# Two scatters of rows in flight at a time in the cross attention of a decoder layer

### What is the reference?

```python
x = x + _L0_attn_ref(_layernorm(x), Wq, Wk, Wv, Wo, bo, rel_pos_bias)          # x: (4, 512, 256)
x = x + _L0_xattn_ref(_layernorm(x), ctx_1024, ...)                            # ctx: (4, 1601, 256), 16 heads of 16
x = x + _L0_ffn_ref(_layernorm(x), classifier_weight, score_bias, gate_up, down)

# in _L0_ffn_ref
logits = x @ classifier_weight.T
scores = jax.nn.softmax(logits, axis=-1)
_, topk_idx = jax.lax.top_k(scores + e_score_correction_bias[None, :], K)      # K = 6 of 40
topk_w = jnp.take_along_axis(scores, topk_idx, axis=1) * SCALE
w_full = jnp.zeros((T, E_T)).at[jnp.arange(T)[:, None], topk_idx].add(topk_w)
out0 = x * w_full[:, E_R:].sum(axis=-1, keepdims=True)
# for each of the 32 routed experts: out + w_e * (silu(gate) * up @ Wd.T)
```

### Which lines change?

Two semaphores take the place of one, the sends count on them in turn, and from the third on a send first waits until the one two before it has landed. The stage's end waits for both.

```diff
+    IN_FLIGHT = 2
...
-        sent = sem("sent")
+        sent = [sem(f"sent{i}") for i in range(IN_FLIGHT)]
...
-                sp.wait_ge(sent, 16 * ROUTED * TT * TOP_K)
+                for landed in sent:
+                    sp.wait_ge(landed, 16 * ROUTED * TT * TOP_K // IN_FLIGHT)
...
                     if n % (TT * TOP_K) == 0:
                         pool.wait_ge(row_ready, t // TT + 1)
+                    if n >= IN_FLIGHT:
+                        pool.wait_ge(sent[n % IN_FLIGHT], 16 * (n // IN_FLIGHT))
                     pool.indirect_dma_start(
                         out=rows, out_offset=bass.IndirectOffsetOnAxis(ap=place_i[:, t, k:k + 1], axis=0),
-                        in_=packed[:, t, :], in_offset=None).then_inc(sent, 16)
+                        in_=packed[:, t, :], in_offset=None).then_inc(sent[n % IN_FLIGHT], 16)
```

### What does the profiler show before the change?

One profiled execution on the slowest core, in us unless ns is written; L12 is line 12 of the kernel. 1 busy time (PEld: TensorE's weight loads), 2 busy tenths in 40 slices (PEclk: granted clock), 3 DMA queues, 4 the chain that ended last, 5 costly groups with the idle time before them and its releaser, 6 DMA issues. The chain is left out here.

```text
span 1484.7 us, 26921 instructions
## 1 busy us (share of the span) xinstructions
PE 1227.2 (83%) x8180; PEld 723.8 (49%) x8180; DVE 780.5 (53%) x2634; ACT 825.8 (56%) x1678; POOL 720.7 (49%) x798
## 2 busy tenths in 40 slices
PE   6999999999998559998999999985657129999950
PEld 4666767766765444332433333321211128888840
DVE  6675575576453683622451353353210438888858
ACT  5665465466462246697679778964456015555420
POOL 2775566576473133550554165034353165555545
PEclk9999999999999889999999999986779559999985
DMA  7965576565352310100110001022221765555547
GB/s 255 346 234 193 180 246 212 177 234 178 137 198 89 119 44 16 31 15 2 46 30 15 23 24 32 1 96 77 71 75 42 304 233 162 168 169 166 165 175 304
DMA packets 148182, 196.22 MB, mean 132 GB/s; under 512 B 13088, under 2 KB 134576, under 8 KB 147008
## 3 DMA queue, kind: packets, MB, share of 16 engines
q1 hardware_dynamic: 137280, 164.08, 33.1%
q0 software_dynamic: 10752, 30.26, 5.8%
HBM read 71.59 MB, written 122.70 MB: 131 GB/s over the span
## 5 line engine op out<-in xcount | busy, mean ns | idle before, releaser
L1345 ACT ACTIVATE xa_probs<-xa_banks 128x1024 f32<-128x1024 f32 (+1 forms) x416 | 403.8, 1045 | 164.3 <-PE xa_banks L1198 106.1
L327 POOL TENSOR_SCALAR sa_probs<-sa_probs,sa_recip 128x128 f32<-128x128 f32 (+3 forms) x256 | 274.9, 1087 | 176.3 <-DVE sa_recip L581 176.1
L1213 PE MATMUL xa_banks<-xa_probs,xa_v_one 128*17 128x512 f32 (+1 forms) x1664 | 229.4, 622 | 7.2 <-ACT xa_q_aug L1293 4.5
L460 ACT ACTIVATE sa_probs<-sa_probs,sa_neg_max 128x128 f32<-128x128 f32 (+3 forms) x256 | 141.9, 555 | 148.2 <-DVE sa_neg_max L518 148.1
L1198 PE MATMUL xa_banks<-xa_q_aug,xa_k_aug 32*128 32x512 f32 (+1 forms) x1664 | 161.2, 460 | 64.7 <-issue 31.0
L1867 POOL DMA_INDIRECT parts<-mo_y,mo_dest x128 | 122.7, 959 | 95.5 <-DVE mo_dest L2118 87.3
L1198 PEld LDWEIGHTS xa_banks<-xa_q_aug,xa_k_aug 32*128 32x128 f32 (+1 forms) x1664 | 65.0, 188 | 165.5 <-ACT xa_probs L1345 101.8
L518 DVE CUSTOM_DVE_ANT_0 sa_probs<-sa_ps,sa_toeplitz 128x128 f32<-128x128 f32 (+3 forms) x256 | 115.4, 487 | 38.3 <-PE sa_ps L390 35.5
L1924 PE MATMUL mo_banks<-mo_w_all,mo_xs_t 128*128 x512 | 134.1, 385 | 0.0
L578 DVE COPY sa_pt<-sa_ptr 128x128 f32<-128x128 f32 (+3 forms) x128 | 62.7, 490 | 104.1 <-PE sa_ptr L401 103.9
L401 PE MATMUL sa_ptr<-sa_ident,sa_probs 128*128 128x128 f32 x640 | 94.5, 275 | 6.7 <-ACT sa_pt L483 3.5
(11 more groups left out here) (308 smaller groups left out, 2397.8 us busy)
## 6 DMA issues: line engine op xcount, KB each, us to landing
rows<-sa_blank SPq DMA_DIRECT2D x128, 548.0 KB, 3.5
mo_xs<-rows SPq DMA_DIRECT2D x128, 137.0 KB
parts<-sa_blank SPq DMA_DIRECT2D x96, 128.0 KB, 3.6
mo_w_all<-parts SPq DMA_DIRECT2D x16, 768.0 KB, 15.3
mo_w_all<-in_gate_up_p SPq DMA_DIRECT2D x4, 2048.0 KB
xa_raw<-in_ctx_t SPq DMA_DIRECT2D x24, 256.0 KB, 2.8
sa_toeplitz<-extended_bias SPq DMA_DIRECT2D x8, 512.0 KB, 7.4
mo_w_all<-in_down_p SPq DMA_DIRECT2D x4, 1024.0 KB
```

The lines of the kernel that those rows point to most:

```text
L327: pool.tensor_scalar(probs[:, t % SLOTS, 0:w], probs[:, t % SLOTS, 0:w], recip[:, col:col + 1], None, ALU.mult).then_inc(probs_ready, 1)
L460: act.activation(probs[:, t % SLOTS, 0:w], probs[:, t % SLOTS, 0:w], ACT.Exp, bias=neg_max[:, i:i + 1], scale=-1.0, accum_out=sums[:, i:i ...
L1213: last = pe.matmul(banks[32 * i:32 * i + XD + 1, 6 + group % 2, :], v_one[b % 2][0:m, c, 4 * g + i, :], probs[0:m, (2 * j + i // 2) % RING ...
L1345: act.activation(probs[0:m, n % RING, :, :], banks[0:m, 2 * (n % 3):2 * (n % 3) + 2, :], ACT.Exp).then_inc(probs_ready, 1)
```

### What were the times without the change?

| | |
|---|---|
| median of three runs | 1490.8 us (1488.61 to 1490.86) |
| the profiled execution, its span | 1486.58 us, 1484.7 us |
| busy: PE, ScalarE, VectorE, GpSimd | 83%, 56%, 53%, 49% of the span |
| scatters of the change (L1010), GpSimd | 72, 972.1 to 1138.5 us, median 960 ns |
| idle ahead of them between two in a row | 0.30 us |
| stores of blank rows in 128 KB pieces, issue to landing | 3.6 us |
| ScalarE's idle, 960 to 1200 us, releaser "remote" | 52.5 us in 9 waits, longest 13.9 us |

### What did the forecast say?

The prediction took GpSimd, with 72 scatters at 1.9 us or 137 us, to set the end of the cross attention's last batch. Of some 45 us lost about 17 would come back, for 1474 us, range 1448 to 1500.

### What happened to the run time?

The kernel now needs 2.9% less time.

The kernel with the change takes 1447.38 us (median of four runs, 1442.08 to 1449.08), the kernel before 1490.83 us beside it: a ratio of 0.9706, 95% interval 0.9684 to 0.9729, or 43.4 us less. The profiled execution took 1446.78 us, its span is 1444.9 us.

What follows compares the result with a forecast made beforehand.

Steps and rivals of the forecast that it cites:

- the bursts of scatters slow ScalarE and TensorE: Last batch of the cross attention: ScalarE ends 9 and 7 activations under scatters, 22 when quiet; some 45 us lost.
- instruction fetches are what is held up: Last batch of the cross attention: scatters issued back to back hold up instruction fetches; ScalarE waits 8.9 us for an unplaced releaser.
- the pace is what matters: Cross attention's scatters: a slower pace, about 1.9 us a scatter instead of 1.27, may be enough against the stalls.
- the 1.7 us between scatters in the experts' stage is slow enough: Experts: scatters every 1.7 us, paced by VectorE, leave TensorE at nine tenths and more.
- a scatter would take 1.9 us: Cross attention, with the change: about 1.9 us a scatter instead of 1.27, from some 3.6 us to landing.
- 72 of them, 137 us, would set the last batch's end on GpSimd: Last batch of the cross attention: 72 scatters at 1.9 us are 137 us on GpSimd, which then sets its end.
- of 45 us lost 17 were to come back: Last batch of the cross attention: about 17 us of some 45 us lost return, giving 1474 us.
- the other way out, 1510 us: Cross attention: stall goes with a scatter in flight, bursts grow by half with the same loss; slower had chance 0.30.

### Why was the prediction half right?

The main cause of the gain: 72 indirect scatters issued one behind the other on GpSimd, 1.27 us from start to start, delayed ScalarE and VectorE in the last batch, which went on microseconds after TensorE's work was done by the records. ScalarE's waits of this kind were 52.5 us. Setting the scatters further apart ends most of them: with the change they are 6.6 us and the kernel takes 1447.4 us for 1490.8. With a fill on GpSimd that sets the scatters 1.6 us apart, and no wait for a landing, none is left and it takes 1446.9 us.

- That the bursts of scatters slow ScalarE and TensorE, and that the loss lies there: right, and shown with the scatters left out, which takes 1429.65 us (one run) and leaves no such wait. The loss was put at some 45 us, from ScalarE's rate in windows without scatters; it is 60.8 us.
- That instruction fetches are what is held up: wrong. From 997 to 1019 us of the kernel before, in which one wait of 6.68 us and nearly all of one of 8.90 us lie, the DMA queues moved 768 packets of scatters, 528 of a store and no packet of instructions. ScalarE's own instructions were in place and waited for TensorE: the exponential that started at 1019.32 us has a wait instruction ahead of it (L1344), for TensorE's products, and that one ended at 1015.07 us, 0.02 us behind TensorE's signal. Of ScalarE's six waits over 5 us in the batch, four have no instruction packet in them, and two have one that was done 5 us before the wait ended. That the kernel came out faster owes nothing to this reading; it goes with the next step, on the pace. The Trainium skill, "Runtime: NRT & Kernel Launch", section "Instruction fetch mechanics", says that an engine's sequencer refills its instructions over a DMA queue of its own, in blocks of 16 KiB. The trace agrees, with 1.31 MB in 80 packets on q8 (the 70 of q14 are of 8 KiB); by that rule a late refill would have left a packet near the end of a wait, and none is there.
- That the pace is what matters, and that the 1.7 us between scatters in the experts' stage is slow enough: right, as far as the runs go. Fixed distances of 1.41, 1.6 and 1.62 us take 1464.7, 1446.9 and 1449.3 us, and rows of under half the bytes at the old pace still take 1486.8 us. Whether the distance itself does it, or a third scatter on its way at once, stays open.
- That a scatter would take 1.9 us and that 72 of them, 137 us, would set the last batch's end on GpSimd: wrong, and this step failed the sum. The 1.9 us were worked out from the 3.6 us that a blank store needs to land; a scatter's landing releases the next but one 2.9 us after its start, and the distance grew only from 1.27 us to 1.53 us in the median, with 26 of 71 still at 1.4 us or less. The last scatter starts 127.2 us after the first (977.52 to 1104.71 us), and in that time GpSimd also stands idle for rows and for VectorE's results. The whole stretch to the stage's last addition took 131.5 us, less than the 137 us put on GpSimd alone. After the last scatter GpSimd still waits 3.1 us for VectorE's last normalised group, so with the change it is not GpSimd that ends the batch. A little more distance makes it so: with the fill that sets the scatters 1.6 us apart, ScalarE's last exponential ends 20.5 us before the last scatter starts. GpSimd's timeline with the change:

```profile
1104.71 0.96 POOL L1014 DMA_INDIRECT rows<-xa_k_area,xa_place_i  x1 [0.64 <-DMA rows<-xa_k_area,xa_place_i]
1108.78 0.72 POOL L1042 TENSOR_TENSOR xa_x<-xa_x,xa_o_norm 128x256 f32<-128x256 f32 x1 [3.10 <-DVE xa_o_norm L1528]
```

- So of 45 us lost 17 were to come back, for 1474 us; 43.4 of 60.8 came back. The time lies 0.6 us under the range's lower end of 1448 us.
- That the stall might go with any scatter in flight, so that longer bursts lose more (the other way out, 1510 us): it didn't. In the window with the change in which GpSimd is busiest with scatters (30 us, 19 of them) ScalarE ends 24 activations, 1.25 us each; before, 7 in 26 us.

The Trainium skill, "DMA: Bandwidth & Descriptors", section "Anatomy of one DMA — SWDGE (gpsimd) path", puts a fixed 2.0 us on each DMA of GpSimd and adds the bytes at 436 GB/s. For 128 rows of 1096 bytes that is 2.3 us, an estimate by that page; the trace has 2.9 us from start to release, of which 0.97 us are GpSimd's own instruction, and the measured 2.9 us are what the pairs go by.

### What carries over to other kernels?

An indirect DMA that nobody waits for isn't free: look at the other engines' rows while GpSimd issues a run of them, and compare their rate with a window that has none. If they thin out, give the issues a distance, by a limit on how many are in flight or by any work between them, and take the smallest that works; here 1.6 us was enough, while at 1.27 us the scatters cost 61 us. More than that only lengthens the issuing engine's own run, which at 1.6 us already outlasted ScalarE's work. Take a landing's duration for such a sum from a transfer of the same kind and queue, where the trace has one.

### What was not expected of the hardware?

Scatters that use 28% of the DMA engines' time delay engines that have no data in common with them. Between TensorE's recorded end and the start of the engine that needs its result, 5.9 us (ScalarE, start at 1007.99 us) and 6.7 us (VectorE, start at 1019.50 us) went by, while ScalarE's result reached TensorE in 0.05 us in the same burst. Matmul ends in a profile are modelled, so these rows alone leave open whether TensorE's signals came late or its matmuls ended late. One wait speaks for the signals: ScalarE's wait that ended at 1015.1 us was, by the program's count, for products that the records end at 1002.11 us, and TensorE had by then begun the 16 matmuls that come after them, from 1009.06 us on. What in the scatters does it stays open. Their closeness matters, and halving their bytes changed nothing. The Trainium skill, "SBUF — State Buffer", section "Who interferes with whom", has it that a DMA doesn't contend with a compute engine, and that TensorE and ScalarE wait for nobody at their ports. No run here looks at a port; for the engines' pace the measurement decides, and by it ScalarE's same 104 instructions took 179.0 us with the scatters 1.27 us apart and 131.5 us with the change.

The stalls cost clock as well. Busy time by window in the kernel before (TensorE, its weight loads, VectorE, ScalarE, GpSimd; then granted clock, DMA share, GB/s):

```profile
999.00:1002.00 3.00, 2.75 (x28) 0.46 (x24) 2.72 (x20) 2.28 (x3) 2.30 (x3) 1.00 0.29 108
1002.00:1005.00 3.00, 0.11 (x4) 0.00 (x0) 1.62 (x4) 0.00 (x0) 2.39 (x3) 1.00 0.35 130
1005.00:1008.00 3.00, 0.00 (x0) 0.00 (x0) 0.00 (x0) 0.01 (x1) 2.24 (x3) 0.73 0.74 265
1008.00:1011.00 3.00, 1.94 (x12) 0.66 (x16) 0.00 (x0) 2.03 (x2) 2.24 (x3) 0.50 0.28 104
```

TensorE works 0.11 us of the six from 1002 to 1008, its granted clock falls from 1.00 to 0.50, from 2.4 to 1.2 GHz, and eight products that took 1.05 us at 1001.06 us take 1.91 us at 1010.22 us, by the timeline:

```profile
1010.22 1.91 PE L1213 MATMUL xa_banks<-xa_probs,xa_v_one 128*17 128x512 f32 x8
```

With most of the stalls gone the last batch's mean clock is 0.94 for 0.79, and TensorE is busy 13.0 us less for the same work (117.74 to 104.72).
